# A residual add, a norm scaling and the rotary tables placed elsewhere in a six-layer transformer kernel

**Trace summary.** One profiled execution on the slowest core, in us unless ns is written; L12 is line 12 of the kernel. 1 busy time (PEld: TensorE's weight loads), 2 busy tenths in 40 slices (PEclk: granted clock), 3 DMA queues, 4 the chain that ended last, 5 costly groups with the idle time before them and its releaser, 6 DMA issues.

```text
span 2189.6 us, 74554 instructions
## 1 busy us (share of the span) xinstructions
PE 1985.9 (91%) x33032; PEld 1351.4 (62%) x33032; DVE 1623.7 (74%) x1635; ACT 1294.5 (59%) x1547; POOL 1382.3 (63%) x1403
## 2 busy tenths in 40 slices
PE   4899898699989999999999999998999999999986
PEld 1344444367666677666766666766667766666764
DVE  5666551688787788868887788878887887888762
ACT  1355455566755676657666665665667665765642
POOL 1000000899787779778876796878777967787720
PEclk7799999799999999999999999999999999999998
DMA  3141100123233223332233222232222332222221
GB/s 102 47 127 35 43 24 21 33 70 74 68 79 72 66 64 78 84 72 65 61 81 84 72 64 63 62 86 77 72 66 65 82 82 69 65 62 61 65 65 44
DMA packets 133633, 146.27 MB, mean 67 GB/s; under 512 B 60600, under 2 KB 75196, under 8 KB 132544
## 3 DMA queue, kind: packets, MB, share of 16 engines
q1 hardware_dynamic: 133312, 141.51, 25.8%
HBM read 30.51 MB, written 5.44 MB: 16 GB/s over the span
## 4 chain that ended last, share of the span: by engine, by line
DVE 37%; PE 28%; POOL 11%; issue 9%; ACT 8%; SPq 5%; DMA 1%; DVEq 0%; POOLq 0%; ACTq 0%
DVE arena L722 8%; DVE ss L714 5%; DVE arena L763 5%; SPq L1266 4%; POOL arena L1107 4%; DVE arena L627 4%; DVE arena L753 4%; PE banks L409 3%; DVE mx_t L749 3%; PE banks L481 3%; PE banks L576 3%; PE banks L392 2%; POOL arena L1115 2%; PE banks L472 2%; PE banks L512 2%
## 5 line engine op out<-in xcount | busy, mean ns | idle before, releaser
L1107 POOL TENSOR_TENSOR arena<-arena,tab_sl 128x512 f32<-128x512 f32 x384 | 548.0, 1458 | 35.0 <-ACT arena L916 28.5
L1115 POOL TENSOR_TENSOR arena<-arena 128x1024 f32<-128x1024 f32 x192 | 494.1, 2594 | 0.0
L945 ACT ACTIVATE arena<-arena 128x1024 f32<-128x1024 f32 x96 | 101.6, 1058 | 531.4 <-DVE arena L753 531.4
L722 DVE TENSOR_TENSOR arena<-arena,rn 128x1024 f32<-128x1024 f32 x192 | 355.7, 1893 | 80.1 <-POOL rn L1083 80.1
L472 PE MATMUL banks<-w_qkv,arena 128*128 128x512 f32 x768 | 357.6, 609 | 7.4 <-ACT arena L908 5.5
L539 PE MATMUL banks<-arena 64*64 64x32 f32 x12288 | 249.4, 225 | 34.8 <-DVE arena L753 34.6
L481 PE MATMUL banks<-ident,arena 128*128 128x128 f32 x1536 | 234.7, 310 | 48.1 <-DVE arena L763 30.0
L539 PEld LDWEIGHTS banks<-arena 64*64 64x64 f32 x12288 | 238.3, 137 | 49.2 <-DVE arena L753 39.9
L627 DVE TENSOR_REDUCE arena<-banks 128x1 f32<-128x1024 f32 (+7 forms) x176 | 175.2, 1027 | 106.3 <-PE banks L373 105.9
L481 PEld LDWEIGHTS banks<-ident,arena 128*128 128x128 f32 x1536 | 198.3, 160 | 68.5 <-DVE arena L763 47.3
L472 PEld LDWEIGHTS banks<-w_qkv,arena 128*128 128x128 f32 x768 | 139.6, 191 | 158.4 <-issue 149.9
(11 more groups left out here) (108 smaller groups left out, 3153.6 us busy)
## 6 DMA issues: line engine op xcount, KB each, us to landing
arena<-arena SPq DMA_DIRECT2D x1512, 64.0 KB
arena<-parts_dram SPq DMA_DIRECT2D x64, 144.0 KB
w_qkv<-Wqkv SPq DMA_DIRECT2D x6, 1024.0 KB, 5.3
parts_dram<-arena SPq DMA_DIRECT2D x12, 256.0 KB, 3.0
w_o<-Wo SPq DMA_DIRECT2D x6, 512.0 KB
w_qkv<-Wqkv SPq DMA_DIRECT2D x6, 512.0 KB, 4.6
arena<-X SPq DMA_DIRECT2D x24, 128.0 KB
arena<-X SPq DMA_DIRECT2D x24, 127.0 KB
```

The lines of the kernel that those rows point to most:

```text
L722: e.tensor_tensor(to, to, rn[n // 2 % 2][:, n % 2, HEADS * m:HEADS * (m + 1)].unsqueeze(2).to_broadcast([P, HEADS, HEAD_DIM]), ALU.mult).t ...
L1107: e.tensor_tensor(qk_sw[:, m, :].rearrange("p (h d) -> p h d", d=HEAD_DIM)[:, :, d:d + HALF], raw[:, m, :].rearrange("p (h d) -> p h d", d ...
L1115: e.tensor_tensor(to, to, qk_sw[:, m, :], ALU.add).then_inc(S["rs"], 1)
```

**Starting point.**

| | before |
|---|---|
| median of 3 runs | 2194.61 us (2186.34 to 2194.78) |
| profiled execution, its own time | 2191.42 us |
| span of the profiled execution | 2189.6 us |
| PE busy | 1985.9 us, 91% |
| PEld busy | 1351.4 us, 62% |
| DVE busy | 1623.7 us, 74% |
| ACT busy | 1294.5 us, 59% |
| POOL busy | 1382.3 us, 63% |
| DMA queue q1 | 141.51 MB, 25.8% of 16 engines' span |

**Computes.**

```python
def ref(x):                                  # (2, 1024, 128) f32
    xn = layernorm(x)
    return x + attn(xn) + ffn_stack(xn)       # two independent parts

# attn: 16 heads of 8 dims, causal, (2, 1024) tokens, output scrambled and times W_O (first part)

def ffn_stack(x):                             # second part, 6 layers
    for i in range(6):
        x = attn_layer(shift_tokens(x), Wqkv[i], q_scale[i], k_scale[i], Wo[i]) + x
        x = ffn_layer(shift_tokens(x), ln_g[i], ln_b[i], W1[i], b1[i], W2[i], b2[i]) + x
    return x

def attn_layer(x, Wqkv, qs, ks, Wo):          # 16 heads of 64 dims, window 32
    q, k, v = heads(split(x @ Wqkv, 3))
    q, k = l2norm(q) * qs, l2norm(k) * ks     # qs, ks: 64 gains of this layer
    q = q * cos * scale + rotate_half(q) * sin * scale
    k = k * cos / scale + rotate_half(k) * sin / scale
    out = local_attention(q, k, v)            # each window of 32 sees itself and the one before
    return merge(out) @ Wo

def ffn_layer(x, g, bln, W1, b1, W2, b2):     # inner width 341
    xn = (x - mean) / sqrt(var + 1e-5) * g + bln
    a, gate = split(xn @ W1 + b1, 2)
    return a * gelu(gate) @ W2 + b2
```

**Change tried.** VectorE: at `k == 1` the feed-forward residual stands behind the subtraction of the scores, where it stood ahead of the scaling. The scaling of a tile (`scale`) that stood at the head of step `k == 0` stands in the step before (`k == 3`), ahead of the gates. GpSimd: there are two copies of each rotary table, one for even and one for odd layers. The base tables are loaded into the copy from DRAM once a layer, in the step `s % 16 == 4` of the layer before, and are scaled in place by the gains at the steps `s % 16 == 7` (cosine) and `s % 16 == 9` (sine), where the tables were made from a resident base in the layer's first step. The two resident base tables are gone.

```diff
@@ -94,7 +94,7 @@
         return by
 
 
-SEMAPHORES = """x_in x_in1 ident_in masks_in wa_in wout_in tabs_in w0_in w1_in qk_in v_in gain0_in gain1_in ones_out
+SEMAPHORES = """x_in x_in1 ident_in masks_in wa_in wout_in cos_in sin_in w0_in w1_in qk_in v_in gain0_in gain1_in ones_out
 parts0_out parts1_out xa_in rows_out ya_out ya_back out_done
 ln_step ln_var ln_root x_norm masks_b wdiag ones_set a_xT a_xnT a_proj a_hi a_rest a_mid a_lo a_vproj a_va va_set
 a_sc a_max a_mstep a_mlo a_mT a_mrows a_wsc a_exp a_gather a_acc a_accT a_recip a_cat a_out a_y
@@ -140,7 +140,6 @@
         ident_b = cst_b[:, 0:P]
         mask_rows, mask_cols, pick = cst_b[:, P:2 * P], cst_b[:, 2 * P:3 * P], cst_b[:, 3 * P:4 * P]
         win_b = sb("win_b", [P, 2, 8, 2 * WINDOW], BF16)
-        base_c, base_s = sb("base_c", [P, tiles, 2, HEAD_DIM]), sb("base_s", [P, tiles, 2, HEAD_DIM])
         X = sb("X", [P, all_tiles, P])
         RS = 2 * HEADS
         rs_g, minus_half = sb("rs_g", [P, 2 * RS]), sb("minus_half", [P, tiles])
@@ -153,7 +152,7 @@
         w_2 = [sb(f"w_2{s}", [P, nf, P]) for s in range(2)]
         vecs = [sb(f"vecs{s}", [P, 2 + 2 * nf]) for s in range(2)]
         qk_gain = sb("qk_gain", [P, 2, HEAD_DIM])
-        tab_cl, tab_sl = sb("tab_cl", [P, tiles, 2, HEAD_DIM]), sb("tab_sl", [P, tiles, 2, HEAD_DIM])
+        tab_cl, tab_sl = [[sb(f"{name}{i}", [P, tiles, 2, HEAD_DIM]) for i in range(2)] for name in ("tab_cl", "tab_sl")]
         ss, rn = [[sb(f"{name}{i}", [P, 2, RS]) for i in range(2)] for name in ("ss", "rn")]
         mx_t, sm_t, rs_o = sb("mx_t", [P, HEADS]), sb("sm_t", [P, HEADS]), [sb(f"rs_o{i}", [P, HEADS]) for i in range(2)]
 
@@ -762,7 +761,7 @@
                     w.wait_ge(S["raw"], 2 * n + m + 1)
                     e.tensor_tensor(qk_rot[n % 4][:, m, :].rearrange("p (h d) -> p h d", d=HEAD_DIM),
                                     banks[:, pair_of["proj", n, m], :].rearrange("p (h d) -> p h d", d=HEAD_DIM),
-                                    tab_cl[:, t, m, :].unsqueeze(1).to_broadcast([P, HEADS, HEAD_DIM]),
+                                    tab_cl[l % 2][:, t, m, :].unsqueeze(1).to_broadcast([P, HEADS, HEAD_DIM]),
                                     ALU.mult).then_inc(S["rc"], 1)
 
             def ff_stats(G):
@@ -799,12 +798,12 @@
             for s in range(steps):
                 G, k = (s - FF) // GROUP, (s - FF) % GROUP
                 ff_here = s >= FF and G < n_groups
-                if s >= FF and k == 1 and G > 0:
-                    ff_residual(G - 1)
-                if 0 <= s - 3 < n_tiles:
+                if 0 <= s - 3 < n_tiles and not (s - 1 >= FF and k == 0 and G <= n_groups):
                     scale(s - 3)
                 if 0 <= s - 4 < n_tiles:
                     subtract(s - 4)
+                if s >= FF and k == 1 and G > 0:
+                    ff_residual(G - 1)
                 if 0 <= s - 1 < n_tiles:
                     norms(s - 1)
                 if s < n_tiles:
@@ -817,6 +816,8 @@
                 if ff_here and k == 1:
                     ff_stats(G)
                 if ff_here and k == 3:
+                    if 0 <= s - 2 < n_tiles:
+                        scale(s - 2)
                     ff_gate(G)
 
             w.wait_ge(S["ya_back"], 16)
@@ -1034,23 +1035,24 @@
             for b in range(1, batches):
                 ln_root(b)
 
-            def load_cos(l):
+            def scale_cos(l):
                 w.wait_ge(S["gain0_in"], 16 * (l + 1))
                 w.wait_ge(S["gain1_in"], 16 * (l + 1))
-                w.wait_ge(S["tabs_in"], 32)
-                w.wait_ge(S["rc"], 2 * all_tiles * l)
-                e.tensor_tensor(tab_cl[:, :, :, :], base_c[:, :, :, :],
-                                qk_gain[:, :, :].unsqueeze(1).to_broadcast([P, tiles, 2, HEAD_DIM]), ALU.mult).then_inc(S["tab_c"], 1)
-
-            def load_sin(l):
-                w.wait_ge(S["sw"], 4 * all_tiles * l)
+                w.wait_ge(S["cos_in"], 16 * (l + 1))
+                tab = tab_cl[l % 2][:, :, :, :]
+                e.tensor_tensor(tab, tab, qk_gain[:, :, :].unsqueeze(1).to_broadcast([P, tiles, 2, HEAD_DIM]), ALU.mult).then_inc(S["tab_c"], 1)
+
+            def scale_sin(l):
+                w.wait_ge(S["gain0_in"], 16 * (l + 1))
+                w.wait_ge(S["gain1_in"], 16 * (l + 1))
+                w.wait_ge(S["sin_in"], 16 * (l + 1))
                 for d, o in ((0, HALF), (HALF, 0)):
-                    e.tensor_tensor(tab_sl[:, :, :, d:d + HALF], base_s[:, :, :, d:d + HALF],
-                                    qk_gain[:, :, o:o + HALF].unsqueeze(1).to_broadcast([P, tiles, 2, HALF]), ALU.mult
+                    tab = tab_sl[l % 2][:, :, :, d:d + HALF]
+                    e.tensor_tensor(tab, tab, qk_gain[:, :, o:o + HALF].unsqueeze(1).to_broadcast([P, tiles, 2, HALF]), ALU.mult
                                     ).then_inc(S["tab_s"], 1)
 
-            load_cos(0)
-            load_sin(0)
+            scale_cos(0)
+            scale_sin(0)
 
 
             w.wait_ge(S["ya_out"], 16 * batches)
@@ -1106,7 +1108,7 @@
                     for d, o in ((0, HALF), (HALF, 0)):
                         e.tensor_tensor(qk_sw[:, m, :].rearrange("p (h d) -> p h d", d=HEAD_DIM)[:, :, d:d + HALF],
                                         raw[:, m, :].rearrange("p (h d) -> p h d", d=HEAD_DIM)[:, :, o:o + HALF],
-                                        tab_sl[:, t, m, d:d + HALF].unsqueeze(1).to_broadcast([P, HEADS, HALF]), ALU.mult
+                                        tab_sl[l % 2][:, t, m, d:d + HALF].unsqueeze(1).to_broadcast([P, HEADS, HALF]), ALU.mult
                                         ).then_inc(S["sw"], 1)
                 for m in (1, 0):
                     w.wait_ge(S["sw"], 4 * n + 4 - 2 * m)
@@ -1123,12 +1125,12 @@
 
             for s in range(steps):
                 G, k = (s - FF) // GROUP, (s - FF) % GROUP
-                if s and s < n_tiles and s % all_tiles == 0:
-                    load_cos(s // all_tiles)
                 if 0 <= s - 1 < n_tiles:
                     rotate(s - 1)
-                    if s < n_tiles and s % all_tiles == 0:
-                        load_sin(s // all_tiles)
+                if s % all_tiles == 7 and s // all_tiles + 1 < layers:
+                    scale_cos(s // all_tiles + 1)
+                if s % all_tiles == 9 and s // all_tiles + 1 < layers:
+                    scale_sin(s // all_tiles + 1)
                 if 0 <= s - 2 < n_tiles and (s - 2) % tiles == 0:
                     first_values(s - 2)
                 if s >= FF and k == 2 and G < n_groups:
@@ -1170,6 +1172,12 @@
                 w.wait_ge(S["tab_c"], l)
                 for m, name in enumerate(("q_scale", "k_scale")):
                     e.dma_start(qk_gain[:, m, :], ins[name][l:l + 1, :].to_broadcast([P, HEAD_DIM])).then_inc(S[f"gain{m}_in"], 16)
+
+            def load_tables(l):
+                w.wait_ge(S["rc"], max(0, 2 * all_tiles * (l - 1)))
+                w.wait_ge(S["sw"], max(0, 4 * all_tiles * (l - 1)))
+                for tab, name, done in ((tab_cl, "tab_c", "cos_in"), (tab_sl, "tab_s", "sin_in")):
+                    e.dma_start(tab[l % 2][:, :, :, :], ins[name].rearrange("(t p) m d -> p t m d", p=P)).then_inc(S[done], 16)
 
             def load_stacks(g):
                 b = g // A_GROUPS
@@ -1231,8 +1239,7 @@
                     if g == 0:
                         load_stacks(2)
                     if g == 1:
-                        for tab, src in ((base_c, ins["tab_c"]), (base_s, ins["tab_s"])):
-                            e.dma_start(tab[:, :, :, :], src.rearrange("(t p) m d -> p t m d", p=P)).then_inc(S["tabs_in"], 16)
+                        load_tables(0)
                         load_gains(0)
                         load_layer(0)
                     if g == 2:
@@ -1294,6 +1301,7 @@
                     load_layer(G // (batches * halves) + 1)
                 if s % all_tiles == 4 and s // all_tiles + 1 < layers:
                     load_gains(s // all_tiles + 1)
+                    load_tables(s // all_tiles + 1)
             w.wait_ge(S["ss_sum"], n_tiles)
             e.dma_start(YA, scratch.rearrange("b (t p) d -> p (b t) d", p=P)).then_inc(S["ya_back"], 16)
             for t0 in range(0, all_tiles, GROUP):
```

**After the run.**

| | before | after |
|---|---|---|
| median of 4 runs | 2194.70 us (2186.34 to 2196.90) | 2105.64 us (2101.59 to 2128.67) |
| profiled execution, its own time | 2191.42 us | 2128.67 us |
| span of the profiled execution | 2189.6 us | 2126.9 us |

A forecast was written before the change was run, and what follows sets the result against it. The prediction took TensorE as nearly the limit, with 64.6 us of waits for VectorE to win from. It summed 18 + 30 - 5 = 43 us and forecast 2153 us, range 2122 to 2184.

The forecast's parts named there:

- TensorE is the engine to feed, and it waits for VectorE: Second part: TensorE is nearly the limit; its idle time mostly waits for VectorE, 34.6 us for subtraction, 30.0 us for rotation.
- The scaling should run in the wait for the feed-forward product, and the residual can follow: At `k == 1`: scaling before the wait, residual behind the subtraction; subtraction about 2 us earlier, rotation over 1 us.
- VectorE's order brings 1 us a group, 18 us in all: Plain groups, without a layer's first steps: VectorE's new order gains 1 us each, 18 us, towards a 67 us floor.
- The gain stays within TensorE's waits for the subtraction and the rotation, 64.6 us: Second part: the summed gain of 43 us lies within TensorE's 64.6 us of waits for VectorE's subtraction and rotation.
- The layer start gives back 30 us, less 5 for the moved work: Layer-start groups fall from 77.10 to 71 us, 30 us over five; moved table work and added transfers cost 5 us.
- The way to slower: the scaling ahead of the gates makes them wait: Scaling ahead of the gates delays gates and feed-forward products 1.5 us in 24 groups, about 2230 us; chance of slower 0.05.

**Why the prediction was right in direction and too small.**

The kernel took 89 us less, where the prediction had summed up 43 (which gives 2152 us, not the 2153 stated). The main cause of the 89 us is VectorE's order: moving the residual alone gave 48 us (ratio 0.9783, 0.9752 to 0.9814), the scaling ahead of the gates alone 21 us, both together 70 us (ratio 0.9683, 0.9660 to 0.9705). The tables gave another 15 to 20 us on top (to 0.9612, 0.9554 to 0.9670, so the two intervals just overlap).

- **TensorE is the engine to feed, and it waits for VectorE.** Right. Its wait for the subtraction fell from 34.6 to 3.4 us.
- **The scaling should run in the wait for the feed-forward product, and the residual can follow.** Right, and tested: with the order scaling, residual, subtraction the kernel took 48 us less, as much as with the residual behind the subtraction. The residual's own place made no difference to the time, though behind the subtraction it makes TensorE wait 8.1 us in ten steps of the kernel after.
- **VectorE's order brings 1 us a group, 18 us in all.** This step failed: 70 us were measured, nearly four times as much. The 1 us came from one group of four steps, of 69.0 us and with a scaling of 3.28 us, taken as the plain case. It was the fastest of a layer's four: two of the others take 72 us, and the one with the layer start 77. The step `k == 1` read in it is at a place of the layer where moving the residual won next to nothing (15.6 and 15.7 us), because there the scaling waits for GpSimd's norms in any order (5.1 us in the kernel after). In every second step `k == 1` the norms are ready. There the old order held the scaling back until it fell beside GpSimd's additions and took 5.1 us, and the step fell from 19.5 to 14.6 or from 18.0 to 14.9 us. TensorE's gaps there were small, 0.8 us each, but behind them its granted clock fell in six of nine such steps (0.54 to 0.77 over 7.5 us), and in one with 0.54 matmuls that take 3.9 us took 6.9 (16 transposes 3.68 and four matmuls 3.18, against 1.97 and 1.88).
- **The gain stays within TensorE's waits for the subtraction and the rotation, 64.6 us.** This bound was none. It left out other waits, as that for the normalisation (17.2 us), and waits don't contain what a slower clock adds, since that is booked as busy. TensorE's busy time fell by 45.4 us for the same matmuls, 36 us of it in the transposes (234.7 to 208.1 us) and the four matmuls behind them (193.3 to 184.0 us). Its mean granted clock rose from 0.940 to 0.953. Not all of that is time won, since slower matmuls also fill what is otherwise a wait: a step at the same place was 0.8 to 2.1 us longer on average where the transposes were slow. Between 620 and 2000 us, batches of 16 transposes over 2.8 us were 18 before and 7 after; at these prices the eleven fewer would be an estimated 10 to 20 us of the 89.
- **The layer start gives back 30 us, less 5 for the moved work.** The mechanism was right: the layer-start step fell by 6.9 us (26.7 to 19.8). But the step ahead of it grew from 14.7 to 16.6 us, and the price of the moved work was too low for the old order. With that order the tables alone gave 9 us (ratio 0.9974, 0.9947 to 1.0000): the moved table work delayed GpSimd, and other steps grew (17.8 to 20.0 us at one place). With both orders changed they gave 15 to 20 us. With no table work after the first layer at all the ratio was 0.9571 (0.9555 to 0.9587), so some 9 us more are left in it, which isn't clear of noise.
- **The way to slower: the scaling ahead of the gates makes them wait.** It didn't. It ran for 2.35 to 4.35 us, mostly 4.18, in a stretch that had been idle, and VectorE's idle time ahead of the gates fell from 162.8 to 80.1 us.

"TensorE: Matmul & The Clock Gate" of the Trainium skill, under "What's actually happening", says that a clock gate sets TensorE to one of two rates by how busy it has lately been. The trace agrees as far as it goes: the granted clock was 1.00 where TensorE ran through and 0.54 over 7.5 us behind two gaps of 0.8 us, and no batch of transposes without a wait ahead of it was slow. Yet behind two such gaps the clock stayed at 1.00 in three of nine steps, and the transposes took 2.23 us.

**What to carry to other kernels.**

Ahead of a wait in an engine's order put the work that is ready, above all work that others wait for; whatever stands behind the wait then needs no slack. Read the period of every repeat before taking one as typical, since the cost may sit in half of them. Where TensorE is near its limit, its waits are not a ceiling for the gain: behind small gaps its clock can fall, and that comes back as busy time.

**What the runs showed of the hardware.**

An operation of VectorE with two SBUF inputs takes very different times beside GpSimd. The scaling took 1192 to 3386 ns an instruction in the kernel before, while the rotation, with one input from PSUM and as many elements, stayed between 1207 and 1226 ns. In rare cases it takes far longer. In the profiled execution of the kernel after, the normalisation of the attention (L741, mostly 1.3 us) took this long, and GpSimd ran through meanwhile:

```profile
1349.77 11.44 DVE L741 TENSOR_TENSOR arena<-arena,rs_o 128x1024 f32<-128x1024 f32 x1
```

```profile
1348.77 2.51 POOL L1051 TENSOR_TENSOR tab_sl<-tab_sl,qk_gain 128x512 f32<-128x512 f32 x2
1351.25 4.27 POOL L1109 TENSOR_TENSOR arena<-arena,tab_sl 128x512 f32<-128x512 f32 x4
1355.49 4.63 POOL L1117 TENSOR_TENSOR arena<-arena 128x1024 f32<-128x1024 f32 x2
```

VectorE finished 1.1 us after GpSimd's last instruction, at 1361.21 us. TensorE idled 8.42 us for it. Two more such cases (8.12 and 8.47 us) stand in the same execution, all three in steps in which GpSimd also scales a table; together they are 24 us over the usual time, and TensorE waited 20.9 us for them. That execution took 2128.67 us, the three others 2101.59 to 2106.14, so these cases fit the difference, though only one execution was profiled. In the traces of the other kernels, the one before among them, no normalisation took over 2.2 us.

"SBUF — State Buffer" of the Trainium skill, under "SBUF: two separate sides", says that a VectorE operation with two SBUF inputs and a GpSimd operation that reads SBUF shut each other out of a shared pair of ports, each for a whole instruction. The short cases fit that (3.28 us for two multiplications of 1.2 us each); during the 11.44 us GpSimd ran several instructions, not one.
